# One attention and expert kernel: full-width transposition of row maxima, new queue orders, f32 groups in halves

## The chip, the cores and the metric

The kernel runs on one core of one Trainium2 chip. A core has a matrix engine (TensorE, PE in the profile; PEld is its weight load), VectorE (DVE), ScalarE (ACT), GpSimd (POOL) and SyncE (SP), which here only issues DMAs. Each engine works through its own list in order and waits on semaphores that others raise. The metric is the device time of one execution in microseconds; a comparison takes the median of several.

## The reference

8192 tokens of 256 features pass a layer norm, two windowed attentions (windows of 128 and of 256 tokens, 16 heads of 16 features), their weighted sum, a layer norm, and a residual. Then each token goes to one of 32 experts.

```python
lqs = x @ proj_local
gqs = x @ proj_global
local_out = _sliding_window_attn(lqs, Wl_in, bl_in, Wl_out, bl_out, 128)
global_out = _sliding_window_attn(gqs, Wg_in, bg_in, Wg_out, bg_out, 256)
fused = w[0] * local_out + w[1] * global_out
...
x = x + _layernorm(attention(_layernorm(x)))
...
probs = softmax(xt @ w_router); top1 = argmax(probs)
g, u = buf @ w_gate, buf @ w_up
y = (silu(g) * u) @ w_down
x = x + _layernorm(xt + y[slot] * gate)
```

Inside a window, scores get a mask that adds 1 above the diagonal, and a softmax over the whole window.

## The kernel before

**Windows and steps.** The tokens are 32 windows of 256 rows. A software pipeline of 36 steps runs over them: in step s, window a = s is projected, b = s-1 has the maxima of its score rows taken, c = s-2 has its exponentials and its product with the values, d = s-3 its output projection and norms, f = s-4 its routing. After the steps come the 16 pairs of experts, which the change does not touch.

**Slots.** A step has 24 slots k, 0 to 7 for pairs of heads of the local attention, 8 to 23 for the heads of the global one. In every slot PE makes the scores of unit k of window c (`scores`, L1425 and L1433, with the mask matmul L1428 or L1435) and the row scores of unit k of window b (`row_scores`, L1508 and L1511). ACT takes the exponential of the first (L764), DVE the maximum of the second (L1026). Each kind has two PSUM banks, so PE can be two units ahead of ACT and of DVE. Everything else is put into slots by tables written out by hand, `PE_AT`, `ACT_AT` and `DVE_AT`: a name and the slot in which the engine does it. Within a slot the order is that of the code of `step`.

**The f32 work.** `project` makes p0 to p3 (queries and keys, local and global): four matmuls of 256 columns each in f32, L1471. `project_v` makes v0 and v1, two of 512 columns, L1480. op0 and op1 are the output projection, four matmuls each, L1619. `values` g0 to g3 multiply the exponentials with the values, in column groups of 32 (L1448, L1458). xnT and x2T are f32 transpositions (L1558, L1552). The p, v, x2T, xnT, router (lg, L1573) and counting (cs) results share two banks, PJ, in the order of their slots.

**Splitting.** ACT writes the high bfloat16 part of a projection (`projected_high`, L775), DVE the remainder (L1010), ACT the middle part (mid, L781), POOL the low part (`low_part`, L551). SP copies the parts into `stack` (`spread_local`, L404; `spread_global`, L413), from which the row scores and scores are made.

**Row maxima.** DVE splits the negated maxima of 256 rows and 16 heads into three bfloat16 parts, `mparts`, 48 columns for each of the two halves q of the window. `maxima_T` transposes the halves one after the other with two matmuls (L1527), ACT copies the result to `mT` (L824), and SP puts it into three rows of `stack` (`maxima_in`, L425), where it takes part in the scores. mT_g is the global one, mT_l the local one; the global must be there by slot 8, the local by slot 0 of the next step.

**SP and POOL.** Their lists have no slots; their orders are those of their `step`. SP's list is plain from the rows further down. POOL makes the factors of the layer norms (`inv_std`), the low parts, the scatter of routed rows (`scatter`, two indirect DMAs a step) and sums of 256 rows (x1, L618; `residual`, L557).

## Time and profile before

| | us |
|---|---|
| median of 3 runs (lowest, highest) | 1492.4 (1490.3, 1495.8) |
| the profiled execution, its own time | 1489.7 |
| its span, first to last instruction | 1487.8 |
| PE busy in the span | 1431.8 |
| DVE busy | 1215.1 |
| ACT busy | 875.5 |
| POOL busy | 722.7 |

The profile is of one execution. Its page gives busy times, queues and the costliest groups of instructions; the trace behind it can be asked for a timeline, for waits, and for stretches. Lines (L1471) are those of the kernel before. Matmuls are pipelined, so the start of one to the start of the next is what it holds the engine for; the length given with it is longer. A wait is idle time of an engine, put down to what ended it; "issue" means that nothing the profile shows did.

### The profile page before, as it was taken

Reading aid. Unit: us, or ns where it says so; the run is one execution under the profiler, and the core shown is the slowest. Engines: PE = TensorE matmul, PEld = TensorE weight load, DVE = VectorE, ACT = ScalarE, POOL = GpSimd, SP = SyncE. Lnnn points to the kernel's source line nnn. Section 1 sums busy time; section 2 is a strip of 40 time slices with the busy share of each in tenths; the row PEclk is TensorE's granted clock in tenths of the full one; section 3 lists DMA queues with packets and bytes.
Section 4 is the critical chain, followed back from the end, with each engine's and each line's share of the span. In section 5 each row is a group of like instructions: output and inputs, shape, how many; then the busy total and the mean of one; then the engine's idle time right before and its main releaser. Section 6 shows DMA issues by size and latency. Waiting matters only on the chain. (4 is left out here: it accounts for less than half of the span.)

```text
span 1487.8 us, 38369 instructions
## 1 busy us (share of the span) xinstructions
PE 1431.8 (96%) x13021; PEld 1045.0 (70%) x13021; DVE 1215.1 (82%) x3509; ACT 875.5 (59%) x1907; POOL 722.7 (49%) x1133
## 2 busy tenths in 40 slices
PE   7889999999999999999999999999999888999996
PEld 4566777777777777777777777777777555777774
DVE  6677888888888888888888888888888873788887
ACT  3356767667767676676777767667776542222221
POOL 4113555444554445444445555455554432566666
PEclk9999999999999999999999999999999999999998
DMA  8997666666666766766666666676767413546441
GB/s 146 173 232 195 117 116 112 113 113 115 114 114 111 114 116 115 119 113 113 113 115 112 112 114 115 114 114 113 114 110 107 119 31 113 155 136 200 153 152 55
DMA packets 253411, 183.32 MB, mean 123 GB/s; under 512 B 29446, under 2 KB 251849, under 8 KB 253216
## 3 DMA queue, kind: packets, MB, share of 16 engines
q1 hardware_dynamic: 232976, 165.14, 58.7%
q10 hardware_dynamic: 13328, 12.00, 2.9%
q0 software_dynamic: 6912, 3.73, 1.3%
q8 instruction: 104, 1.70, 0.6%
q14 instruction: 91, 0.75, 0.2%
HBM read 55.78 MB, written 38.04 MB: 63 GB/s over the span
## 5 line engine op out<-in xcount | busy, mean ns | idle before, releaser
L1026 DVE TENSOR_REDUCE mx<-bank 128x2 f32<-128x512 f32 (+1 forms) x768 | 509.0, 671 | 123.3 <-PE bank L1508 100.2
L764 ACT ACTIVATE pt<-bank 128x512 f32<-128x512 f32 x768 | 436.7, 596 | 147.8 <-PE bank L1435 130.3
L1471 PE MATMUL bank<-xnT,weff 128*128 128x256 f32 x1024 | 247.4, 385 | 1.3 <-ACT xnT L856 0.8
L551 POOL TENSOR_TENSOR parts<-rest,parts 128x512 bf16<-128x512 f32 x128 | 149.3, 1166 | 193.0 <-ACT parts L781 193.0
L1471 PEld LDWEIGHTS bank<-xnT,weff 128*128 128x128 f32 x1024 | 186.9, 191 | 26.6 <-ACT xnT L856 1.0
L1511 PE MATMUL bank<-stack 96*128 96x256 bf16 x1024 | 197.0, 273 | 7.1 <-DVE mx L1026 6.9
L1433 PE MATMUL bank<-stack 128*128 128x256 bf16 x1024 | 195.8, 272 | 1.9 <-ACT pt L764 1.4
L1511 PEld LDWEIGHTS bank<-stack 96*128 96x128 bf16 x1024 | 85.5, 97 | 93.9 <-issue 48.3
L775 ACT ACTIVATE parts<-bank,bqk 128x256 bf16<-128x256 f32 x256 | 106.6, 468 | 66.4 <-PE bank L1471 64.0
L1662 PE MATMUL bank<-eT,ew 128*128 128x320 f32 x512 | 143.3, 433 | 0.8 <-ACT eT L898 0.8
L1435 PE MATMUL bank<-tri,identb 128*128 128x226 bf16 x512 | 133.2, 260 | 0.0
L1458 PE MATMUL bank<-pt,v_pad 128*32 128x256 f32 x2048 | 123.8, 382 | 0.8 <-ACT pt L764 0.8
L1662 PEld LDWEIGHTS bank<-eT,ew 128*128 128x128 f32 x512 | 95.9, 190 | 37.7 <-issue 1.4
L1480 PE MATMUL bank<-weff,xnT 128*128 128x512 f32 x256 | 121.2, 596 | 0.9 <-DVE base L1118 0.9
L1010 DVE SCALAR_TENSOR_TENSOR rest<-bank,bqk,parts 128x256 f32<-128x256 f32 x256 | 108.7, 465 | 11.1 <-ACT parts L775 11.0
L1619 PE MATMUL bank<-wo,OnT 128*128 128x256 f32 x496 | 117.5, 380 | 0.0
L1433 PEld LDWEIGHTS bank<-stack 128*128 128x128 bf16 x1024 | 93.8, 97 | 23.9 <-ACT pt L764 9.9
L527 POOL TENSOR_TENSOR ve<-mv,eps 128x2 f32<-128x2 f32 x128 | 25.9, 203 | 171.2 <-DVE mv L947 168.7
L1425 PE MATMUL bank<-stack 128*128 128x128 bf16 x1024 | 100.0, 220 | 6.4 <-ACT pt L764 6.4
L907 ACT ACTIVATE sg<-bank 128x320 f32<-128x320 f32 x64 | 28.0, 437 | 132.7 <-PE bank L1662 132.7
L1508 PE MATMUL bank<-stack 96*128 96x128 bf16 x1024 | 100.2, 220 | 5.4 <-issue 4.7
L557 POOL TENSOR_TENSOR obuf<-obuf,xrow 128x512 f32<-128x512 f32 x32 | 40.5, 1266 | 125.9 <-ACT obuf L814 125.9
(169 smaller groups left out, 2722.9 us busy)
## 6 DMA issues: line engine op xcount, KB each, us to landing
stack<-parts SPq DMA_DIRECT2D x384, 128.0 KB, 4.7
stack<-parts SPq DMA_DIRECT2D x768, 64.0 KB, 2.9
slots_scratch<-zeros ACTq DMA_DIRECT2D x16, 650.0 KB, 5.4
xr<-x SPq DMA_DIRECT2D x32, 256.0 KB
out<-obuf SPq DMA_DIRECT2D x32, 256.0 KB, 3.3
ew<-w_gate SPq DMA_DIRECT2D x32, 256.0 KB, 4.2
ew<-w_up SPq DMA_DIRECT2D x32, 256.0 KB, 4.9
ew<-w_down SPq DMA_DIRECT2D x32, 256.0 KB, 4.4
```

The lines of the kernel that those rows point to most:

```text
L551: pool.tensor_tensor(parts[:, j, 2, :], rest[:, j % 2, :], parts[:, j, 1, :], ALU.subtract).then_inc(lo_ready, 1)
L764: act.activation(pt[:, u % PTR, :], S2[u % 2][:, :], ACT.Exp).then_inc(p_ready, 1)
L1010: last = dve.scalar_tensor_tensor(rest[:, j % 2, cols], pj_bank(f"p{j}")[:, cols], bqk[:, b, 2 * qk + t:2 * qk + t + 1], parts[:, j, 0, co ...
L1026: dve.reduce_max(dst, src, AX.X).then_inc(s1_read, 1)
L1433: pe.matmul(bank[:, kb * WIN:(kb + 1) * WIN], k_stack(par, 1, u - LU, kb * P, P), q_stack(par, 1, u - LU, 0, WIN), start=(kb == 0), stop=F ...
L1435: last = pe.matmul(masked, identb[:, :], tri[:, 0:GLO_COLS].unsqueeze(1).to_broadcast([P, 2, GLO_COLS]), start=False, stop=True)
L1458: last = pe.matmul(PV[32 * h4:32 * h4 + 32, half * WIN:(half + 1) * WIN], v_pad[:, par, kb, 1, 8 * (g - 2) + 4 * half + h4, :], pt[:, (u0 ...
L1471: last = pe.matmul(bank[:, t * WIN:(t + 1) * WIN], weff[:, b, c, qk * D + t * P:qk * D + (t + 1) * P], xnT[:, par, c, :], start=(c == 0), ...
L1480: last = pe.matmul(pj_bank(f"v{q}")[:, :], xnT[:, par, c, q * P:(q + 1) * P], weff[:, :, c, 2 * D:3 * D], start=(c == 0), stop=(c == 1))
L1511: last = pe.matmul(bank[:, n * WIN:(n + 1) * WIN], q_stack(par, 1, u - LU, n * P, P, NPART), k_stack(par, 1, u - LU, 0, WIN, NPART), start ...
L1619: last = pe.matmul(TR[:, q * D:(q + 1) * D], OnT[:, n // 2, n % 2, q * P:(q + 1) * P], wo[:, n, :], start=(n == 0), stop=(n == 3))
L1662: last = pe.matmul(banks[2 + 2 * m + n][:, 0:CAP], ew[:, e % 3, n, c, m * P:(m + 1) * P], eT[:, p % 2, c, e % 2 * CAP:(e % 2 + 1) * CAP], ...
```

## The change

Five things are changed.

1. `mparts` becomes a view of `mcols`, a tile of 128 columns of which 96 are used (both halves q), the rest zero from one memset on DVE. `maxima_T` is one transposition with 128 columns of weights. `mT` has 96 rows of 128 columns, and `maxima_in` puts it into `stack` with two DMAs, one for each half.
2. p0 to p3, v0, v1, op0 and op1 are each issued in two halves, in the slots of the table `HALVES`. x2T goes from slot 3 to 4, cs from 14 to 12, p1 from 5 to 10 and 11, and the tables of ACT and DVE follow.
3. SP's list: `xr` and `xw` first, the global maxima between the two global copies of the second half, the local maxima behind both local copies.
4. POOL's list: the scatter of a window comes one step later, low_part(1) behind the factors of the first norm of d, low_part(3) ahead of the sum for x1.
5. In step 1, 11 instead of 18 filler matmuls (`keep_warm`).

```diff
-        mparts = sb("mparts", [P, 2, 2, 3, NH], bf16)
-        mT = sb("mT", [48, 2, WIN], bf16)
+        mcols = sb("mcols", [P, 2, P], bf16)
+        mparts = mcols[:, :, 0:MROWS].rearrange("p b (q r h) -> p b q r h", q=2, h=NH)
+        mT = sb("mT", [MROWS, 2, P], bf16)
...
-        PE_AT = {"xnT": 0, "p0": 2, "x2T": 3, "mT_g": 4, "p1": 5, "lg": 5, "op0": 7, "op1": 9, "p2": 11, "cs": 14, "mT_l": 13, "p3": 15, "v0": 17, "v1": 20, "g3": 1, "g0": 5, "g1": 12, "g2": 18}
+        HALVES = {"p0": (2, 3), "op0": (6, 7), "op1": (8, 9), "p1": (10, 11), "p2": (13, 14), "p3": (15, 16), "v0": (17, 19), "v1": (20, 21)}
+        PE_AT = {"xnT": 0, "g3": 1, "x2T": 4, "mT_g": 4, "g0": 5, "lg": 5, "g1": 12, "cs": 12, "mT_l": 13, "g2": 18,
+                 **{name: halves[0] for name, halves in HALVES.items()}}
...
-                sp.dma_start(stack[NPART:KROWS, par, b, 0, :, :, :].rearrange("r h t n -> r (h t) n"), mT[:, b, :]
-                             ).then_inc(m_in[b], 16)
+                for q in range(2):
+                    sp.dma_start(stack[NPART:KROWS, par, b, 0, :, :, q * P:(q + 1) * P].rearrange("r h t n -> r (h t) n"),
+                                 mT[q * MROWS // 2:(q + 1) * MROWS // 2, b, :]).then_inc(m_in[b], 16)
...
                     inv_std_again(f, par)
+                    if num(s) <= LATE and exists(back(f)):
+                        scatter(back(f), 1 - par)
...
-                if f and (num(s) < LATE or num(s) == NW + 3):
+                if num(s) == NW + 3:
                     scatter(f, par)
-                if num(s) == NW + 3:
                     residual(f, par)
+                if a:
+                    low_part(3, a)
...
-            def project(j, a, s, par):
+            def project(j, t, a, s, par):
...
-                for t in range(2):
-                    for c in range(2):
-                        last = pe.matmul(bank[:, t * WIN:(t + 1) * WIN], weff[:, b, c, qk * D + t * P:qk * D + (t + 1) * P],
-                                         xnT[:, par, c, :], start=(c == 0), stop=(c == 1))
-                last.then_inc(pj_full, 1)
+                    last = pe.matmul(bank[:, t * WIN:(t + 1) * WIN], weff[:, b, c, qk * D + t * P:qk * D + (t + 1) * P],
+                                     xnT[:, par, c, :], start=(c == 0), stop=(c == 1))
+                if t == 1:
+                    last.then_inc(pj_full, 1)
...
-                trb = TR[:, :].bitcast(bf16)
-                for q in range(2):
-                    last = pe.transpose(trb[0:48, q * P:(q + 1) * P], mparts[:, b, q, :, :].rearrange("p r h -> p (r h)"), identb[:, :])
-                last.then_inc(mT_full[b], 1)
+                pe.transpose(TR[:, 0:P // 2].bitcast(bf16), mcols[:, b, :], identb[:, :]).then_inc(mT_full[b], 1)
...
-                    if num(s) == 1 and 2 <= k < 20:
+                    if num(s) == 1 and k in (1, 4, 5, 6, 7, 8, 9, 12, 18, 22, 23):
                         keep_warm(1)
```

PE, slots 3 to 5 of a step before, from the x2T transpositions (`ident,xn`) on to p1 (`xnT,weff`); the lines of the changed kernel are some eight higher:

```order
L1552 MATMUL bank<-ident,xn 128x128 x4
L1508 MATMUL bank<-stack 128x128 x4
L1425 MATMUL bank<-stack 128x128 x4
L1428 MATMUL bank<-tri,identb 128x4x98
L1527 MATMUL bank<-identb,mparts 48x128 x2
L1508 MATMUL bank<-stack 128x128 x4
L1425 MATMUL bank<-stack 128x128 x4
L1428 MATMUL bank<-tri,identb 128x4x98
L1448 MATMUL bank<-pt,v_pad 32x128 x16
L1573 MATMUL bank<-xn2T,wr 32x64 x8
L1471 MATMUL bank<-xnT,weff 128x256 x4
```

The same place now, from the second half of p0 on:

```order
L1479 MATMUL bank<-xnT,weff 128x256 x2
L1518 MATMUL bank<-stack 128x128 x4
L1433 MATMUL bank<-stack 128x128 x4
L1436 MATMUL bank<-tri,identb 128x4x98
L1559 MATMUL bank<-ident,xn 128x128 x4
L1535 MATMUL bank<-identb,mcols 128x128
L1518 MATMUL bank<-stack 128x128 x4
L1433 MATMUL bank<-stack 128x128 x4
L1436 MATMUL bank<-tri,identb 128x4x98
L1456 MATMUL bank<-pt,v_pad 32x128 x16
L1580 MATMUL bank<-xn2T,wr 32x64 x8
L1518 MATMUL bank<-stack 128x128 x4
```

x2T has moved next to the transposition of the global maxima, which is one instruction, and p1 has left slot 5.

ACT before, from slot 17 (mid3, `parts<-rest`, and v0, `v_pad`) over the norm for the next window (`xn<-xw`) and v1 to the exponential (`pt`) of slot 23:

```order
L781 ACTIVATE parts<-rest 128x512
L787 ACTIVATE v_pad<-bank 128x32x16
L764 ACTIVATE pt<-bank 128x512
L794 ACTIVATE xn<-xw,mr,rstd 128x256 x2
L764 ACTIVATE pt<-bank 128x512 x2
L787 ACTIVATE v_pad<-bank 128x32x16
L764 ACTIVATE pt<-bank 128x512 x2
L794 ACTIVATE ybuf<-ybuf,mr,rstd 128x256 x2
L764 ACTIVATE pt<-bank 128x512 x2
L856 ACTIVATE xnT<-bank 128x512
```

The same place now, from mid2 on:

```order
L788 ACTIVATE parts<-rest 128x512
L771 ACTIVATE pt<-bank 128x512
L801 ACTIVATE xn<-xw,mr,rstd 128x256 x2
L771 ACTIVATE pt<-bank 128x512
L788 ACTIVATE parts<-rest 128x512
L771 ACTIVATE pt<-bank 128x512
L794 ACTIVATE v_pad<-bank 128x32x16
L771 ACTIVATE pt<-bank 128x512
L794 ACTIVATE v_pad<-bank 128x32x16
L771 ACTIVATE pt<-bank 128x512
L801 ACTIVATE ybuf<-ybuf,mr,rstd 128x256 x2
L771 ACTIVATE pt<-bank 128x512 x2
L863 ACTIVATE xnT<-bank 128x512
```

Of mid3, v0 and v1, only v1 stood behind the norm for the next window; now all three do, with one exponential between each and the next.

SP before, one step from the first global maxima (`mT`) on:

```order
L425 DMA stack<-mT 3x16x256
L413 DMA stack<-parts 16x8x256 x12
L442 DMA xw<-x 128x2x256
L419 DMA out<-obuf 128x2x256
L404 DMA stack<-parts 16x8x512 x6
L425 DMA stack<-mT 3x16x256
L404 DMA stack<-parts 16x8x512 x6
L459 DMA xr<-x 128x2x256
```

SP now, one step from the loads of `xr` and `xw` on:

```order
L440 DMA xr<-x 128x2x256
L445 DMA xw<-x 128x2x256
L417 DMA stack<-parts 16x8x256 x6
L430 DMA stack<-mT 3x16x128 x2
L417 DMA stack<-parts 16x8x256 x6
L423 DMA out<-obuf 128x2x256
L408 DMA stack<-parts 16x8x512 x12
L430 DMA stack<-mT 3x16x128 x2
```

Six copies now stand ahead of the global maxima, and the local maxima stand behind all twelve local copies instead of between them.

## Rows read from the trace of the kernel before

**Rows 1.** the page: span, PE busy, granted clock in 40 slices.
```profile
PE 1431.8 (96%) x13021; PEld 1045.0 (70%) x13021; DVE 1215.1 (82%) x3509; ACT 875.5 (59%) x1907; POOL 722.7 (49%) x1133
...
PEclk9999999999999999999999999999999999999998
```

**Rows 2.** timeline of PE, step marks: start us, us, engine, line, operation.
```profile
136.38 0.27 PE L1558 MATMUL bank<-ident,xn 128*128 128x128 f32 x1
...
1116.74 0.27 PE L1558 MATMUL bank<-ident,xn 128*128 128x128 f32 x1
```

**Rows 3.** timeline of PE, slots 0 to 5 of one step.
```profile
283.38 0.60 PE L1558 MATMUL bank<-ident,xn 128*128 128x128 f32 x4
...
287.19 0.33 PE L1428 MATMUL bank<-tri,identb 128*128 128x392 bf16 x1
287.36 1.89 PE L1471 MATMUL bank<-xnT,weff 128*128 128x256 f32 x8
...
289.70 0.60 PE L1552 MATMUL bank<-ident,xn 128*128 128x128 f32 x4
...
290.58 0.33 PE L1428 MATMUL bank<-tri,identb 128*128 128x392 bf16 x1
290.84 0.29 PE L1527 MATMUL bank<-identb,mparts 128*48 128x128 bf16 x2
291.07 0.40 PE L1508 MATMUL bank<-stack 96*128 96x128 bf16 x4
291.30 0.39 PE L1425 MATMUL bank<-stack 128*128 128x128 bf16 x4
```

**Rows 4.** waits of PEld, 136-1117 us: who for whom, us, times, longest.
```profile
PEld bank L1527 <- issue: 11.2, 54, 0.2
...
PEld bank L1552 <- issue: 4.4, 9, 1.1
```

**Rows 5.** the page and line L1527: durations of weight loads, ns.
```profile
L1433 PEld LDWEIGHTS bank<-stack 128*128 128x128 bf16 x1024 | 93.8, 97 | 23.9 <-ACT pt L764 9.9
...
L1527 PEld LDWEIGHTS bank<-identb,mparts x128: 98/100/103, 46.4 to 1193.0; 128*48 128x48 bf16 x128
```

**Rows 6.** timeline of PE, end of the step, start of the next.
```profile
315.30 1.89 PE L1480 MATMUL bank<-weff,xnT 128*128 128x512 f32 x4
317.03 0.38 PE L1511 MATMUL bank<-stack 96*128 96x256 bf16 x2
...
319.49 0.60 PE L1558 MATMUL bank<-ident,xn 128*128 128x128 f32 x4
319.92 0.39 PE L1508 MATMUL bank<-stack 96*128 96x128 bf16 x4
320.47 0.40 PE L1425 MATMUL bank<-stack 128*128 128x128 bf16 x4 [0.16 <-ACT pt L764]
```

**Rows 7.** timeline of ACT over the same stretch.
```profile
315.44 1.09 ACT L794 ACTIVATE xn<-xw,mr,rstd 128x256 f32<-128x256 f32 x2 [2.19 <-POOL mr L534]
...
318.82 1.11 ACT L794 ACTIVATE ybuf<-ybuf,mr,rstd 128x256 f32<-128x256 f32 x2
319.81 1.10 ACT L764 ACTIVATE pt<-bank 128x512 f32<-128x512 f32 x2
```

**Rows 8.** timeline of SP: the copy of global maxima in the step at 283.38.
```profile
292.36 0.79 SPq L425 DMA_DIRECT2D stack<-mT  x1
```

**Rows 9.** a landing (page, part 6), and a late one, SP and PE.
```profile
stack<-parts SPq DMA_DIRECT2D x768, 64.0 KB, 2.9
...
71.16 0.75 SPq L425 DMA_DIRECT2D stack<-mT  x1
...
76.04 0.39 PE L1433 MATMUL bank<-stack 128*128 128x256 bf16 x2 [0.50 <-DMA stack<-mT]
```

**Rows 10.** timeline of PE: first row maxima of the third step.
```profile
62.31 0.59 PE L1508 MATMUL bank<-stack 96*128 96x128 bf16 x4 [3.04 <-issue]
```

**Rows 11.** timeline of POOL: low_part(2) in the same step.
```profile
311.44 1.17 POOL L551 TENSOR_TENSOR parts<-rest,parts 128x512 bf16<-128x512 f32 x1
```

More of the change, by code:

```diff
@@ L430, in step @@
                 ahead = back(s, -2)
-                if c:
-                    maxima_in(1, c, par)
+                if d:
+                    if exists(back(d, 2)):
+                        wait_alone(sp, x1_ready, nth(back(d, 2), 1))
+                    sp.dma_start(xr[:, 1 - par, :, :], x_w[bass.ds(num(d), 1)].rearrange("w p q f -> (w p) q f")
+                                 ).then_inc(xr_in[1 - par], 16)
+                if a and (ahead[0] is not None or ahead[1] < NW):
+                    wait_alone(sp, xn_ready, nth(a, 1))
+                    sp.dma_start(xw[:, par, :, :], x_w[bass.ds(num(ahead), 1)].rearrange("w p q f -> (w p) q f")
+                                 ).then_inc(x_in[par], 16)
                 if b:
@@ L437, in step @@
                     spread_global(0, 1, b, 1 - par)
+                if c:
+                    maxima_in(1, c, par)
+                if b:
                     spread_global(1, 1, b, 1 - par)
-                if a and (ahead[0] is not None or ahead[1] < NW):
-                    wait_alone(sp, xn_ready, nth(a, 1))
-                    sp.dma_start(xw[:, par, :, :], x_w[bass.ds(num(ahead), 1)].rearrange("w p q f -> (w p) q f")
-                                 ).then_inc(x_in[par], 16)
                 if f and num(s) < NW + 3:
@@ L1617, in step @@
                                 wait(pe, onT_ready[1], d, 2, 1)
-                            for n in range(4):
+                            for n in range(2 * half, 2 * half + 2):
                                 last = pe.matmul(TR[:, q * D:(q + 1) * D], OnT[:, n // 2, n % 2, q * P:(q + 1) * P], wo[:, n, :],
                                                  start=(n == 0), stop=(n == 3))
-                            if q == 1:
+                            if q == 1 and half == 1:
                                 last.then_inc(o_full, 1)
```

68 lines of the change are left out of this document (34 added, 34 removed).

## The prediction

> **What bounds the kernel now.** I read the page first. PE is busy for 96% of the span, at the full granted clock in nearly every slice [rows 1]; DVE with 82% and the others have room. So only what shortens PE's own list, or takes a gap out of it, changes the time. Then the length of a step, from one group of L1558 transpositions (the mark) to the next: 136.38 to 1116.74 are 27 steps [rows 2], 36.31 us each. A quiet one goes from 283.38 [rows 3] to 319.49 [rows 6], 36.11 us. In these 980 of the 1487.8 us PE loses time in three ways.
>
> First, the row maxima. The mask matmul ahead of an ordinary f32 group holds PE for 0.17 us (287.19 to 287.36); ahead of the two transpositions with 48 columns of weights it holds 0.26 us (290.58 to 290.84), and these hold it for 0.23 (290.84 to 291.07) [rows 3]. Four matmuls of 128 columns take 0.23 us together (291.07 to 291.30). PEld has 54 gaps of 0.2 us before L1527, two in each of the 27 steps [rows 4].
>
> Second, the rows for the router. The mean step is 0.20 us longer than the quiet one, and PEld waits before L1552, 9 times and up to 1.1 us [rows 4].
>
> Third, the seam of two steps. Slots 21 to 0 hold little but scores and row maxima, and ACT has a normalisation of 0.99 us (318.82 to 319.81) ahead of the last exponential [rows 7]. PE's L1508 starts at 319.92 and the next L1425 at 320.47 [rows 6]: 0.55 instead of 0.23 us. With small gaps in slots 22 and 23 (0.2 in all) the seam costs some 0.55 us.
>
> **The change, part by part, per step.** *Transposition.* Two uses, each with 0.09 us of gap before it and 0.23 for the pair. One full-width transposition streams 128 columns, a quarter of the 0.23 of four, 0.06 us, and its weights are as wide as its neighbours'. Each use gives 0.09 + 0.23 - 0.06 = 0.26 us, the step 0.53. Bounds per use: 0.08, if the gap stays, and 0.32, if it were free. I take 0.26, since the rows with 128 columns show no gap.
>
> Loading 128 columns takes 97 ns in L1433, and 48 columns take 100 ns in L1527 [rows 5]: the wide load is no dearer. The Trainium skill ("TensorE: Matmul & The Clock Gate", LDWEIGHTS) has the load grow with its columns, columns/1.2 ns, an estimate of 107 against 40 ns: one wide load for two narrow ones would cost 0.03 us more per use, and the sum would be 1.6 us less of a gain. No row here shows that growth.
>
> *f32 groups in halves.* Eight more entries into a group. Entered from a 256-column slot, a group takes 1.73 us (315.30 to 317.03) [rows 6], where its columns alone would take 1.71: 0.01 to 0.02 an entry, +0.1 us. Bounds 0 and 0.2. It buys evenness: of slots with neither f32 nor value work only 22 and 23 are left, so that PE no longer runs ahead of DVE and ACT in pairs elsewhere; there is little of that to win in the quiet step.
>
> *L1552 one slot later.* Now it stands 6.32 us after the mark (289.70) [rows 3]; in slot 4, behind both halves of p0, at 7.2. That covers the usual waits and all but the last 0.2 of the longest: -0.20 us, bounds 0 and -0.20.
>
> *SP.* xr, xw and six copies now go ahead of the global maxima. At no more than 0.79 each they are out 6.3 us into the step, and the maxima are only there later: today they are issued at 292.36 [rows 8], 8.98 after the mark. By my placement (p0 and L1552 ahead of them on ACT, PE's transposition at 7.5) the first half is issued at 8.8 and the second 0.86 later, 9.7. The nearest landing is 2.9 us (64 KB); one of the maxima themselves, in the loaded third step, took from 71.16 to 76.04 [rows 9], 4.9 us. Slot 8, whose scores need them, comes at 7.5 + 0.06 + 0.23 + slot 5 (2.0) + slots 6 and 7 (1.48 each: half of 1.73, and 0.23 + 0.17 + 0.23) = 12.7, two us earlier than now, since p1 has left slot 5. 9.7 + 2.9 = 12.6: covered by 0.1. I add 0.05; bounds 0 and 2.0. The two issues more lie in SP's waits. The local maxima go behind both local copies, and have until the next step.
>
> *POOL.* The scatter goes from before the sum for x1 into the next step, ahead of residual, which waits for ACT anyway; low_part(3) comes ahead of that sum, which waits for ACT's z. Zero; with that cover gone x1 is late and L1552 waits again, at most the 0.20.
>
> *Seam.* Slot 21 now holds v1's second half: ACT can take v1 only 1.4 us into it, then exp 22, z and exp 23 follow: 1.4 + 0.5 + 0.5 + 1.0 + 0.65 = 4.05 us after slot 21 begins. PE needs it at 3.5: slot 21 1.4, slots 22 and 23 0.55 each (1,250 columns, at 512 in 0.23), scores and mask 0.4, transpositions 0.43, row scores 0.23. So 0.55, and 0.05 before scores 0: 0.60 against 0.55 now. The seam is not won: +0.05, bounds -0.55 and +0.3.
>
> Sum: -0.53 + 0.10 - 0.20 + 0.05 + 0.05 = -0.53, a step of 35.8 us. Times 27: -14.3.
>
> *Outside these steps.* The steps before 136 us and the last two have the transposition too, half hidden by waits: -1.5. In the third step PE stands 3.04 us ahead of its first row maxima [rows 10], for local copies that stood behind the local maxima on SP. Now they are ahead, but p1 is made later: -1, bounds -5 and +1. Seven fewer keep_warm matmuls lie in waits: 0; should the clock fall for longer there, +3, the length of that idle stretch. The memset on DVE is hidden by the first loads.
>
> Total -16.8 on the profiled execution's 1489.7 us: 1472.9. The median of the runs shown is 2.7 above that execution: 1475.6. Of the small terms more are bounded on the far side by a gain than by a loss (seam, start), so I round down: **1475 us**.
>
> **Rivals.** *ACT's backlog (slower).* Between the next window's normalisation (L794 xn) and exp 23 ACT now has mid3 and v0 too, 1.0 us more: exp 23 ends 6.0 us after that normalisation starts, where it took 5.0 (315.44 to 320.4 [rows 7]). POOL's factor releases it, 32.06 us after the mark. Its statistics move from slot 16 to 5, so it now waits for low_part(2) alone. That stood at 311.44 [rows 11], 28.06 after the mark, behind y; mid2, its input, goes from slot 14 to 17, and slot 17 begins at 25.8, so I place it at 28, the factor at 30.5. If it is carried along by the three slots (4.2 us), it starts at 32.3 and the factor is there at 34.7. The step then is 35.1 + (34.7 - 29.7) / 2 = 37.6 (half, since the same stall also moves the mark's later work), +35, 1527. It decides from a factor at 32.1 on. For it: today's order hides mid2's age entirely. Against: ACT has free time in slot 17. Chance 0.06.
>
> *Maxima late at slot 8.* Each us of landing over 3.0 costs one a step; at 3.5 the gain is gone, at 4.9 the time is 1492 + 27 x 1.4 = 1530. Against: SP's queue is idle before them. Chance 0.04 for that, 0.06 for half the gain, 1484.
>
> *The gap belongs to the waits, not to the width.* L1527 waits for two semaphores. Then 0.18 less per use, 0.36 x 29 = +10, 1485. Against: p0's L1471 at 287.36 also has two waits and no gap. Chance 0.10.
>
> *The seam and the start go too.* A step of 35.2 and 3 us at the start: 1475 - 16 - 3 = 1456. Chance 0.12.
>
> *As summed:* 1475, own range 1467 to 1483. Chance 0.62.
>
> **Numbers.** 0.5% of 1492.4 is 7.5 us, about what a measurement of this kernel tells from no change; faster means under 1484.9. Faster: 0.62 + 0.12 + half of the 0.16 near 1484 = 0.82; slower 0.08, because part of the two slow cases ends near the old time; same 0.10. The range leaves out the slow cases and the far part of the seam case, under 0.2: 1457 to 1489.
>
> **What would show it.** Right: mask to row scores around the transposition 0.23 us instead of 0.49, no PEld gap there; steps of 35.8, L1552 never waiting; the stall before the second scores still near 0.5. Wrong: a DMA wait before the first global scores; L794 xn over 32 us after the mark; a wait of the third projection (slot 13) for DVE's remainder of p1, which I place 0.2 us ahead of it; half clock for longer in the third step.

## The result, and the profile after

| | before | after |
|---|---|---|
| median, us (lowest, highest) | 1494.3 (1486.6, 1496.0) | 1485.1 (1483.7, 1486.9) |
| span of the profiled execution | 1487.8 | 1483.6 |
| first mark and fifth mark, at | 13.9, 136.4 | 14.5, 149.2 |
| fifth mark to the 32nd, 27 steps | 980.4 | 964.8 |
| from there to the end | 371.1 | 369.5 |

The ratio is 0.995, 95% interval 0.994 to 0.996. So the change gives about 0.5%, less than half of the 1.2% that was forecast. The two spans differ by 4.2 us, and the last three rows say where: 15.6 us won in the steady steps, 12.9 lost up to the fifth mark, 1.6 won behind. A profile is of one execution: that of the kernel before took 1489.7 us, 4.6 less than its median, that of the changed kernel 1485.6, its median, so the spans differ by less than the medians; how much of the 12.9 us a typical pair of executions loses is not shown. Steps are counted from 1; the mark of a step is its first transposition of `xn`, now L1565. (The expectations of e1 and e8 below call the mark at 136.4 or 149.2 us that of the sixth step; it is the fifth.)

The page of the kernel after, PE and the granted clock, in answer to [rows 1]:

```profile
PE 1422.0 (96%) x12950; PEld 1034.5 (70%) x12950; DVE 1261.4 (85%) x3510; ACT 890.2 (60%) x1907; POOL 712.5 (48%) x1133
...
PEclk9889999999999999999999999999999999999998
```

The timeline of PE at the two marks ([rows 2]; start us, us, engine, line, operation), then the slots 3 and 4 of one step with the new transposition ([rows 3]):

```profile
149.25 0.60 PE L1565 MATMUL bank<-ident,xn 128*128 128x128 f32 x4
...
298.95 0.33 PE L1436 MATMUL bank<-tri,identb 128*128 128x392 bf16 x1
299.12 0.60 PE L1559 MATMUL bank<-ident,xn 128*128 128x128 f32 x4
299.56 0.22 PE L1535 MATMUL bank<-identb,mcols 128*128 128x128 bf16 x1
299.61 0.39 PE L1518 MATMUL bank<-stack 96*128 96x128 bf16 x4
...
1114.06 0.60 PE L1565 MATMUL bank<-ident,xn 128*128 128x128 f32 x4
```

All 27 steps between the marks take 35.73 us (to 0.01), where the quiet step before took 36.11 and the mean 36.31. The transposition holds PE for 0.05 us, and there is no gap ahead of it. Waits of PEld from the fifth mark to the 32nd (who for whom: us, times, longest), in answer to [rows 4]:

```profile
PEld bank L1518 <- issue: 11.1, 27, 0.4
PEld bank L1433 <- ACT pt L771: 9.0, 27, 0.3
PEld bank L1479 <- DVE rest L1018: 6.3, 27, 0.2
```

L1535 and L1559 (x2T) wait nowhere in this stretch. New is the third row: in every step the third projection waits 0.24 us in slot 13 for VectorE's remainder of the second. The seam is still there: on PE the scores behind the second row scores wait as in [rows 6]; on ACT the norm of `ybuf` still stands ahead of the exponential ([rows 7]), and the norm for the next window starts 30.6 us after the mark at 292.19.

```profile
328.36 0.39 PE L1518 MATMUL bank<-stack 96*128 96x128 bf16 x4
328.91 0.40 PE L1433 MATMUL bank<-stack 128*128 128x128 bf16 x4 [0.16 <-ACT pt L771]
```
```profile
322.79 1.09 ACT L801 ACTIVATE xn<-xw,mr,rstd 128x256 f32<-128x256 f32 x2 [2.13 <-POOL mr L539]
...
327.29 1.08 ACT L801 ACTIVATE ybuf<-ybuf,mr,rstd 128x256 f32<-128x256 f32 x2
328.27 1.07 ACT L771 ACTIVATE pt<-bank 128x512 f32<-128x512 f32 x2
```

The global maxima are issued 8.55 us after the mark, and the scores that need them start, unhindered, 12.56 us after it ([rows 8]; SP, then PE):

```profile
300.74 1.57 SPq L430 DMA_DIRECT2D stack<-mT  x2
...
304.75 0.38 PE L1441 MATMUL bank<-stack 128*128 128x256 bf16 x2
```

The loss is at the start. From the first mark to the fifth PE stands idle for 22.0 of 134.8 us, where it was 12.3 of 122.5. Timeline of PE, its long waits in the first three steps, in answer to [rows 9, 10]:

```profile
27.41 2.78 PE L1479 MATMUL bank<-xnT,weff 128*128 128x256 f32 x8 [2.70 <-ACT weff L752]
...
51.19 1.13 PE L1479 MATMUL bank<-xnT,weff 128*128 128x256 f32 x4 [1.18 <-DVE rest L1018]
...
69.21 0.59 PE L1433 MATMUL bank<-stack 128*128 128x128 bf16 x4 [6.54 <-DMA stack<-mT]
...
85.16 0.61 PE L1441 MATMUL bank<-stack 128*128 128x256 bf16 x2 [5.57 <-DMA stack<-mT]
...
96.03 1.42 PE L1479 MATMUL bank<-xnT,weff 128*128 128x256 f32 x4 [2.52 <-DVE rest L1018]
```

The granted clock is at half (1.2 GHz) in five stretches of 3.4 to 6.8 us among these waits, up to 100 us; before it was there only from 61.5 to 68.3. The copy waited for at 69 us stands on SP's list behind all twelve local copies and lands some 10 us after its issue. Timeline of SP:

```profile
50.72 8.16 SPq L408 DMA_DIRECT2D stack<-parts  x12
58.99 1.66 SPq L430 DMA_DIRECT2D stack<-mT  x2
```

Before, it was issued at 50.26, between the two sixes, and landed after 6.4.

### The profile page after: what moved, and what is told of

Its sections match the earlier page's. It is cut to its first block and busy times, and to the rows that moved or that the text cites. A ratio compares the mean times of both kernels' runs of the same rounds, so it can differ in the third digit from the quotient of the medians.

```text
span 1483.6 us, 38292 instructions
## 1 busy us (share of the span) xinstructions
PE 1422.0 (96%) x12950; PEld 1034.5 (70%) x12950; DVE 1261.4 (85%) x3510; ACT 890.2 (60%) x1907; POOL 712.5 (48%) x1133
## 5 line engine op out<-in xcount | busy, mean ns | idle before, releaser
L1034 DVE TENSOR_REDUCE mx<-bank 128x2 f32<-128x512 f32 (+1 forms) x768 | 518.7, 679 | 89.4 <-PE bank L1518 45.8
L771 ACT ACTIVATE pt<-bank 128x512 f32<-128x512 f32 x768 | 449.3, 594 | 182.3 <-PE bank L1443 139.3
L1479 PE MATMUL bank<-xnT,weff 128*128 128x256 f32 x1024 | 271.7, 389 | 7.2 <-DVE rest L1018 3.7
L1479 PEld LDWEIGHTS bank<-xnT,weff 128*128 128x128 f32 x1024 | 180.2, 192 | 31.4 <-DVE rest L1018 10.8
L1521 PEld LDWEIGHTS bank<-stack 96*128 96x128 bf16 x1024 | 91.7, 99 | 133.8 <-issue 88.4
L782 ACT ACTIVATE parts<-bank,bqk 128x256 bf16<-128x256 f32 x256 | 107.5, 471 | 42.4 <-PE bank L1479 37.7
L1489 PE MATMUL bank<-weff,xnT 128*128 128x512 f32 x256 | 132.3, 598 | 0.0
L1628 PE MATMUL bank<-wo,OnT 128*128 128x256 f32 x496 | 128.0, 380 | 0.0
L1466 PE MATMUL bank<-pt,v_pad 128*32 128x256 f32 x2048 | 123.8, 382 | 0.8 <-ACT pt L771 0.8
L1441 PEld LDWEIGHTS bank<-stack 128*128 128x128 bf16 x1024 | 97.5, 97 | 23.2 <-DMA stack<-mT 6.1
L1518 PEld LDWEIGHTS bank<-stack 96*128 96x128 bf16 x1024 | 72.6, 97 | 38.4 <-issue 13.3
```

The source lines that it names most:

```text
L771: act.activation(pt[:, u % PTR, :], S2[u % 2][:, :], ACT.Exp).then_inc(p_ready, 1)
L1034: dve.reduce_max(dst, src, AX.X).then_inc(s1_read, 1)
L1441: pe.matmul(bank[:, kb * WIN:(kb + 1) * WIN], k_stack(par, 1, u - LU, kb * P, P), q_stack(par, 1, u - LU, 0, WIN), start=(kb == 0), stop=F ...
L1466: last = pe.matmul(PV[32 * h4:32 * h4 + 32, half * WIN:(half + 1) * WIN], v_pad[:, par, kb, 1, 8 * (g - 2) + 4 * half + h4, :], pt[:, (u0 ...
L1479: last = pe.matmul(bank[:, t * WIN:(t + 1) * WIN], weff[:, b, c, qk * D + t * P:qk * D + (t + 1) * P], xnT[:, par, c, :], start=(c == 0), ...
L1489: last = pe.matmul(pj_bank(f"v{q}")[:, :], xnT[:, par, c, q * P:(q + 1) * P], weff[:, :, c, 2 * D:3 * D], start=(c == 0), stop=(c == 1))
```

## The experiments

Each kernel was timed beside the kernel before, whose median in those comparisons was 1492.4 to 1492.9. The marks of steps 2 to 6 tell how a start went; the last column is the length of the steps behind.

| kernel | median, us | ratio (interval) | marks 2 to 6, us | steps, us |
|---|---|---|---|---|
| before | | | 30.3, 58.7, 101.2, 136.4, 175.0 | 36.1 to 36.7 |
| after | 1485.1 | 0.995 (0.994 to 0.996) | 34.4, 69.9, 114.6, 149.2, 185.0 | 35.73 |
| e7, narrow pair made wide | 1490.8 | 0.999 (0.997 to 1.001) | 31, 60, 103, 138, 178 | 35.68 to 37.5 |
| e6, transposition alone | 1518.6 | 1.018 (1.015 to 1.021) | 31, 60, 103, 138, 180 | 36.0 to 38.9 |
| e8, SP's list alone | 1487.6 | 0.997 (0.995 to 0.998) | 30.4, 64.1, 107.9, 142.9, 179.0 | 36.10 |
| e10, after, SP's old order | 1523.9 | 1.020 (1.019 to 1.022) | 33.6, 63.0, 113.5, 148.8, 188.6 | mean 37.0 |
| e1, the same, steps 1 to 4 | 1488.9 | 0.997 (0.996 to 0.999) | 34.4, 63.1, 111.1, 146.7, 186.7 | 35.73 |
| e4, e1 with the spare rows and 18 fillers | 1485.3 | 0.994 (0.992 to 0.996) | 30.0, 60.3, 110.3, 146.0, 184.5 | 35.73 |
| e2, spare rows | 1482.8 | 0.993 (0.991 to 0.996) | 30.1, 65.6, 111.2, 146.4, 182.1 | 35.73 |
| e5, z in slot 23 | 1492.0 | 1.000 (0.998 to 1.001) | 34.2, 69.7, 114.5, 150.0, 185.7 | 35.78 |
| e11, statistics later | 1479.2 | 0.991 (0.989 to 0.993) | 33.4, 68.6, 112.8, 147.9, 183.4 | 35.52 |
| e9, clears later | 1485.9 | 0.995 (0.993 to 0.997) | 34.6, 69.6, 107.7, 142.1, 185.5 | 35.73 |
| e13, local maxima first in step 2 | 1484.1 | 0.994 (0.992 to 0.996) | 33.3, 62.5, 112.8, 147.5, 183.2 | 35.73 |
| e14, spare rows and bias | 1480.4 | 0.991 (0.990 to 0.993) | 31.0, 67.2, 109.1, 144.1, 179.8 | 35.73 |
| e18, the two and the statistics | 1473.4 | 0.987 (0.985 to 0.990) | 30.5, 66.1, 108.5, 143.3, 178.8 | 35.52 |
| e17, the same, clears moved | 1473.2 | 0.987 (0.985 to 0.990) | 31.4, 66.6, 103.2, 139.0, 177.2 | 35.52 |

### The steady step

**The width of the transposition.** In the kernel before, the pair stays a pair, but each has 128 columns of weights.

```diff
-        mparts = sb("mparts", [P, 2, 2, 3, NH], bf16)
+        mcols = sb("mcols", [P, 2, 2, P], bf16)
+        mparts = mcols[:, :, :, 0:48].rearrange("p b q (r h) -> p b q r h", h=NH)
...
-                    last = pe.transpose(trb[0:48, q * P:(q + 1) * P], mparts[:, b, q, :, :].rearrange("p r h -> p (r h)"), identb[:, :])
+                    last = pe.transpose(trb[:, q * P:(q + 1) * P], mcols[:, b, q, :], identb[:, :])
```

> The kernel before, with two transpositions as before, but each with 128 columns of weights (48 used, the rest zero); one copy into stack as before. Theory, width: the gap of 0.09 us before the pair goes and the pair takes 0.11 instead of 0.23 us, 0.4 us a step, 11 to 12 us in all, about 1482. Rival, waits or the number of transpositions: no change, 1492 to 1495.

No wait of PEld before the transposition is left, with the same two semaphores, so the gap came with the narrow weights. The pair itself now holds PE for 0.10 us where it held it for 0.23. The quiet step fell from 36.11 to 35.68 us. But most of that did not reach the time: from 460 us on the steps grow to as much as 37.5. What grows is seen on Pool, in the sum that needs `xr`, the second copy of the input. The whole change to the transposition, in the kernel before with its SP list, is worse.

```diff
-                sp.dma_start(stack[NPART:KROWS, par, b, 0, :, :, :].rearrange("r h t n -> r (h t) n"), mT[:, b, :]
-                             ).then_inc(m_in[b], 16)
+                for q in range(2):
+                    sp.dma_start(stack[NPART:KROWS, par, b, 0, :, :, q * P:(q + 1) * P].rearrange("r h t n -> r (h t) n"),
+                                 mT[q * MROWS // 2:(q + 1) * MROWS // 2, b, :]).then_inc(m_in[b], 16)
...
+                pe.transpose(TR[:, 0:P // 2].bitcast(bf16), mcols[:, b, :], identb[:, :]).then_inc(mT_full[b], 1)
```

> The kernel before with the first part of the change alone: 96 rows of maxima in one transposition with 128 columns of weights, two copies into stack; tables and queue orders are those before. Theory, that the gap belongs to the width: 0.26 us per use, 0.53 a step, no gap of PEld before the transposition, quiet steps of 35.6 us and the time 13 to 16 us under that before, about 1480. Rival, that the gap belongs to the two waits: 0.08 us per use, about 5 us in all, 1489.

It is 26 us slower than the kernel before. Groups of POOL over the whole span (busy us, mean ns | idle before, and what ended it), of the kernel before, of e7 and of e6:

```profile
L618 POOL TENSOR_TENSOR xrow<-ybuf,xr 128x512 f32<-128x512 f32 x30 | 38.3, 1275 | 15.2 <-DMA xr<-x 14.0
```
```profile
L619 POOL TENSOR_TENSOR xrow<-ybuf,xr 128x512 f32<-128x512 f32 x30 | 38.3, 1277 | 22.7 <-DMA xr<-x 21.8
```
```profile
L621 POOL TENSOR_TENSOR xrow<-ybuf,xr 128x512 f32<-128x512 f32 x30 | 38.4, 1279 | 53.1 <-DMA xr<-x 53.0
```

SP's old order asks for `xr` last in a step. A shorter step leaves less time for it, and the two copies of a transposed tile hold SP for 1.57 us where the one held it for 0.79, twice a step. The sum waits for `xr`; ACT's norm, the transposition of `xn2` and PE wait for the sum: in e6 PE stands before x2T for 23.0 us in all (`ACT xn`), in e7 for 7.7, in the kernel before for 4.3. That it is SP's order that matters is shown by the next two runs; e6 with the new list was not run.

**SP's list.** Alone in the kernel before, and undone in the kernel after (the list as a whole; these are some of its lines):

```diff
-                if c:
-                    maxima_in(1, c, par)
                 if b:
...
+                if d:
+                    if exists(back(d, 2)):
+                        wait_alone(sp, x1_ready, nth(back(d, 2), 1))
+                    sp.dma_start(xr[:, 1 - par, :, :], x_w[bass.ds(num(d), 1)].rearrange("w p q f -> (w p) q f")
+                                 ).then_inc(xr_in[1 - par], 16)
...
+                if c:
+                    maxima_in(1, c, par)
```

> The kernel before with SP's new order alone. Theory A: the loss of the start shows without the rest of the change: PE waits for the maxima's copy at the end of the second step and in the third, the sixth mark is 4 to 8 us later than 136.4, and the steps after it are unchanged at 36.1 to 36.7, so the time is 1498 to 1502. Theory B: within 1 us of before.

> The kernel after with the order of the sync engine's list from the kernel before, in every step. Theory A (the new list is what lets the shorter step stand: in the list before, the residual input is asked for last, it lands late where steps are short, and Pool's residual, ScalarE's row norm and the transposition of xn2 follow it): many steps take over 36.1 us, waits of POOL L618-like rows for the DMA of xr sum to over 20 us, and the median is 1495 to 1515. Theory B (the move of the transposition of xn2 to slot 4 alone took the drift away): every step from the sixth on is 35.7 us, the start is as in the run with the old order in the first four steps, and the median is 1486 to 1489.

Groups of POOL in e8 and in e10:

```profile
L618 POOL TENSOR_TENSOR xrow<-ybuf,xr 128x512 f32<-128x512 f32 x30 | 38.2, 1272 | 5.0 <-ACT ybuf L794 2.9
```
```profile
L627 POOL TENSOR_TENSOR xrow<-ybuf,xr 128x512 f32<-128x512 f32 x30 | 38.3, 1278 | 99.0 <-DMA xr<-x 96.4 <-ACT ybuf L801 2.6
```

With the new list the waits for `xr` are gone and every step of e8 takes 36.10 us, with x2T still in slot 3. Without it POOL in the kernel after waits 96 us for `xr`, and the time is 39 us more, although x2T stands in slot 4: PE no longer waits there, but elsewhere, longest for ACT's exponentials. I had expected e8 to be slower than before, and it is 4.9 us faster. The kernel before pays 2.6 us in its fifth step (38.67) and 2.8 more in eight later ones, both gone in e8. The profiled execution of e8, with its fifth mark 6.5 us late, took 1492.5 us and is the slowest of ten; the others took 1485.1 to 1489.3, so a typical start of e8 loses less than that. So the new list is worth little to the old step, and is what makes the short one possible.

**VectorE's list at slot 12.** The statistics of the attention output go behind the remainder of p1:

```diff
-                    if d and k == at["f"] + 1:
+                    if d and k == at["f"] + 2:
                         wait(dve, f_ready, d)
                         stats(1, fbuf, d)
-                    if d and k == at["f"] + 2:
+                    if d and k == at["f"] + 3:
                         moments(1, d)
```

> The kernel after with one change: VectorE takes the statistics of the attention output (0.66 us) one slot later, behind the remainder of the second projection instead of ahead of it, and their moments one slot later too. Theory A (PE's third projection in slot 13 waits 0.24 us in every step for that remainder, because VectorE has no idle time from slot 7 on): the wait goes, steps of 35.5 us instead of 35.73, and the median is 1478 to 1480. Theory B (VectorE is the bound of the slots 8 to 14 as a whole, so the time comes back as a wait of the local scores for their maxima): steps stay at 35.7 us, rows of the scores waiting for mx appear in slots 13 to 15, and the median is 1484 to 1486.

The timeline of DVE in the kernel after, then in e11:

```profile
310.47 0.74 DVE L947 BATCH_NORM_STATS2 bst<-fbuf 128x6 f32<-128x256 f32 x2
311.13 0.67 DVE L1034 TENSOR_REDUCE mx<-bank 128x2 f32<-128x512 f32 x1
311.72 0.86 DVE L1018 SCALAR_TENSOR_TENSOR rest<-bank,bqk,parts 128x256 f32<-128x256 f32 x2
```
```profile
308.42 0.69 DVE L1034 TENSOR_REDUCE mx<-bank 128x2 f32<-128x512 f32 x1
309.07 0.88 DVE L1018 SCALAR_TENSOR_TENSOR rest<-bank,bqk,parts 128x256 f32<-128x256 f32 x2
309.86 0.74 DVE L947 BATCH_NORM_STATS2 bst<-fbuf 128x6 f32<-128x256 f32 x2
```

The wait of L1479 is gone, the step is 35.52 us, and the time is 5.9 us less than after's: theory A. What DVE has to do was not the bound here, only its order at one place.

**The seam.** The norm of `ybuf` (z) behind the last exponential instead of ahead of it:

```diff
-        ACT_AT = {... "norm0": 18, "mid3": 19, "v0": 20, "v1": 21, "z": 22}
+        ACT_AT = {... "norm0": 18, "mid3": 19, "v0": 20, "v1": 21, "z": 23}
```

> The changed kernel, but ACT makes z (the normalisation ahead of x1) in slot 23, behind the last exponential, instead of in slot 22 ahead of it. Theory, that the seam is ACT's order: the stall of 0.34 us before PE's second scores goes, and most of 0.2 us in slots 22 and 23 stays, the step falls from 35.73 to about 35.4 us and the time by 8 to 10 us, to 1475 to 1477; x1 is half a microsecond later and the router's transposition, which had 1.3 us to spare, does not wait. Rival, that the router's chain takes it back: the step stays at 35.7 with a wait before L1559.

A miss. Timeline of PE in one step of e5: the stall behind the mark is gone, and there is one ahead of the scores that start 6.6 us after it.

```profile
472.25 0.60 PE L1565 MATMUL bank<-ident,xn 128*128 128x128 f32 x4
472.68 0.39 PE L1518 MATMUL bank<-stack 96*128 96x128 bf16 x4
472.91 0.39 PE L1433 MATMUL bank<-stack 128*128 128x128 bf16 x4
...
478.23 0.39 PE L1518 MATMUL bank<-stack 96*128 96x128 bf16 x4
478.83 0.40 PE L1433 MATMUL bank<-stack 128*128 128x128 bf16 x4 [0.21 <-ACT pt L771]
```

The cause is the chain behind z and no backlog of ACT, which stands idle for 2.5 us before the norm of the rows for the router. Timeline of ACT in the kernel after (mark at 292.19), then in e5 (mark at 472.25):

```profile
296.58 1.09 ACT L807 ACTIVATE xn<-xrow 128x256 f32<-128x256 f32 x2 [2.00 <-POOL xrow L539]
```
```profile
477.20 1.09 ACT L807 ACTIVATE xn<-xrow 128x256 f32<-128x256 f32 x2 [2.51 <-POOL xrow L539]
```

POOL's sum needs z, its factor needs the sum, and this norm needs the factor: it starts 4.95 us after the mark instead of 4.39, and the exponentials that PE's next scores wait for stand behind it. So the rival had the right chain, though it put the wait at L1559. The step is 0.05 us longer, and behind the 32nd mark the kernel takes 372.5 instead of 369.5 us.

### The start

**First attempts.** SP's old order in the first four steps, the last spare rows on DVE in slot 13 instead of 8 of the first step, and 18 fillers as before:

```diff
+            def one(s, par):
+                (first_steps if num(s) < 4 else step)(s, par)
```
```diff
-                    if num(s) == 0 and k in (2, 4, 8):
-                        spare_rows(*{2: (1, 0), 4: (0, 1), 8: (1, 1)}[k])
+                    if num(s) == 0 and k in (2, 4, 13):
+                        spare_rows(*{2: (1, 0), 4: (0, 1), 13: (1, 1)}[k])
```
```diff
-                    if num(s) == 1 and k in (1, 4, 5, 6, 7, 8, 9, 12, 18, 22, 23):
+                    if num(s) == 1 and 2 <= k < 20:
```

> The changed kernel, but SP works through steps 0 to 3 in the order of the kernel before (global maxima first, local maxima between the two local copies), and in the new order from step 4 on. Theory A, that the new SP order is what makes the start longer: PE's waits for the copy of the maxima, 6.5 us at the end of the second step and 5.6 us in the third, mostly go, the mark of the sixth step (149.2 us in the changed kernel, 136.4 before) comes 6 to 9 us earlier, and the time is near 1477 us. Theory B, that the fewer filler matmuls and the slower clock they bring are the cause: the waits shrink little and the time stays at 1484 to 1486.

> The changed kernel, but in step 0 DVE writes the last two spare rows in slot 13 instead of slot 8, so behind the remainder of p1 and not ahead of it. Theory A holds that this order is the second part of the loss: PE's wait of 2.7 us for the folded weights before p2 goes, and with it a stretch at half clock; the second mark comes 3 to 4 us earlier and, since SP's list then starts earlier too, 2 to 4 us reach the end: 1481 to 1483 us. Theory B: nothing beyond the clock, under 1 us.

> The changed kernel with the 18 filler matmuls of step 1 in slots 2 to 19, as before. Theory A: PE waits for DMAs at the end of the second step, so fillers in its slots change under 1 us: 1484 to 1486. Theory B, the fillers: the stretches at half clock between 28 and 100 us go and the time falls by 4 to 8 us, to 1477 to 1481.

e2 did what was expected, 2.3 us. The spare rows stood ahead of the remainder of p1, which now comes later, and the folded weights behind it; the wait at 27 us falls to 0.47. The fillers change nothing: 1485.8 (ratio 0.995). e1 is a miss. The third mark comes 6.8 us earlier, but the next step takes 48.0 instead of 44.7 us, and the fifth 40.0 instead of 35.7 (late `xr` again). The three together (e4) gave 1485.3, where 1473 to 1476 was expected. It says this much: with SP's old order in the first steps, the spare rows moved and the old fillers, the fifth mark is still 9.6 us later than before. In its third step PE still waits 4.4 us for the copy of the global maxima and 2.5 for the remainder of p1. That points to the new tables of the halves, by which p1 comes later and slot 8 earlier in a step; no run has them alone.

**What stands beside the copies.** The stretches of the kernel after (stretch, its us, busy us and instructions of PE, PEld, DVE, ACT and POOL, granted clock, DMA share, GB/s) in the start and in a steady step:

```profile
66.00:82.00 16.00, 10.32 (x117) 8.62 (x117) 8.27 (x21) 6.66 (x13) 1.16 (x1) 0.79 1.17 198
82.00:102.00 20.00, 14.31 (x95) 10.55 (x96) 10.22 (x27) 7.14 (x14) 1.15 (x1) 0.74 1.11 277
450.00:486.00 36.00, 35.84 (x370) 26.50 (x369) 32.94 (x94) 26.28 (x57) 17.81 (x31) 1.00 0.74 114
```

The same stretches of the start in the kernel before:

```profile
66.00:82.00 16.00, 14.38 (x139) 11.05 (x141) 9.99 (x23) 8.55 (x18) 2.31 (x2) 0.93 0.98 275
82.00:102.00 20.00, 17.82 (x160) 11.86 (x153) 15.82 (x39) 12.56 (x25) 3.47 (x6) 1.00 1.02 206
```

The DMA engines are full in the start, and were so before the change; what is new is how long PE waits for single copies there. Among what they carry are, in the third and fourth step, 16 clears of the slot buffer, issued by ACT (the DMA part of a page, from 45 to 105 us, which has the eight of the third step):

```profile
slots_scratch<-zeros ACTq DMA_DIRECT2D x8, 650.0 KB, 10.2
```

One experiment moves the clears by a step, one puts the local maxima of the second step where they stood before:

```diff
-                    if s[0] is None and s[1] in (2, 3) and k < 16 and k % 2 == 1:
-                        zero_slots((s[1] - 2) * 8 + k // 2)
+                    if s[0] is None and s[1] in (3, 4) and k < 16 and k % 2 == 1:
+                        zero_slots((s[1] - 3) * 8 + k // 2)
```
```diff
                     spread_local(0, a, par)
+                if b and num(s) == 1:
+                    maxima_in(0, b, 1 - par)
+                if a:
                     spread_local(1, a, par)
-                if b:
+                if b and num(s) != 1:
                     maxima_in(0, b, 1 - par)
```

> The kernel after with one change: the sixteen clears of the slot buffer (650 KB each) are issued in the fourth and fifth step instead of the third and fourth. Theory A (the start is lost because the copies of the maxima queue behind full DMA engines, and the clears keep them full from the third step on; DMA share 1.1 in 82 to 102 us): the wait for the maxima at 85 us (5.6 us) falls to under 2 us, the third step takes 40 us instead of 44.7, the mark of the sixth step comes 3 to 5 us earlier, and the median is 1480 to 1482. Theory B (the copies wait only for the twelve spread copies ahead of them in the same queue): the clears take no part, the wait stays at 5 to 6 us and the median at 1485. A third: moved into the fifth step they collide with the spreads there, and 2 to 4 us come back as waits between 150 and 190 us; the median is then 1484 to 1487. The wait of 6.5 us at 69 us lies ahead of the clears and stays in every case.

> The kernel after with one change: in the second step alone the copy of the local maxima is issued ahead of the second six local spread copies, where it stood before. Theory A (the 6.5 us wait at 69 us comes from the place behind twelve copies, and what follows is a wait of its own): the wait falls to under 1 us, the mark of the third step comes 5 to 6 us earlier (64 instead of 69.9), the third step stays at 44 to 46 us, and the median is 1479 to 1481. Theory B (the first steps are bound by the DMA engines, so what is asked for earlier lands in front of the same backlog): the mark of the third step comes earlier too, but the third step grows by 3 us or more through a longer wait for the global maxima, and the median is 1483 to 1486.

The timeline of PE in e9, then in e13:

```profile
159.67 0.61 PE L1441 MATMUL bank<-stack 128*128 128x256 bf16 x2 [4.87 <-DMA stack<-mT]
```
```profile
62.10 0.38 PE L1436 MATMUL bank<-stack 128*128 128x128 bf16 x4 [1.41 <-DMA stack<-mT]
68.07 0.59 PE L1521 MATMUL bank<-stack 96*128 96x128 bf16 x4 [4.99 <-issue]
83.75 0.61 PE L1444 MATMUL bank<-stack 128*128 128x256 bf16 x2 [5.00 <-DMA stack<-mT]
```

In e9 the wait for the global maxima in the third step is gone and the step takes 38.0 us, 6.7 less; in the fifth it is there, and that step takes 43.4, 7.7 more. In e13 the third mark is 7.4 us earlier (1.1 of it was there by the second), and PE then stands 5 us ahead of its row maxima, as before the change ([rows 10]), which I take for the local copies that went behind. The wait for the global maxima behind it is 5.0 us, no longer than in the kernel after (5.6), so the rival of e13 had the size and not the place. In both runs what is asked for earlier puts off something else.

A third placing had six clears early in the second step, where the share was 0.4 to 0.5, and five each in slots 9 to 17 of the fourth and fifth:

> The kernel after with one change: the sixteen clears of the slot buffer are issued where the trace shows DMA engines with room: six in the first slots of the second step (34 to 44 us, share 0.4 to 0.5), five each in slots 9 to 17 of the fourth and fifth step, behind the copy of the global maxima. In the run with all of them in the first sixteen slots of the fourth and fifth step the third step took 38.0 instead of 44.7 us, and the fifth 43.4 instead of 35.7, both by the wait for the global maxima. Theory A (a clear delays a maxima copy only if it is issued within a few us of it): the third step keeps 38 us, the fourth and fifth stay under 36.5, and the median is 1478 to 1480. Theory B (the clears cost their DMA time wherever they stand): the time comes back in the second or fifth step, median 1484 to 1487.

It took 1487.4 us (ratio 0.997, 0.995 to 0.998), 2 us more than after: theory B. The fourth and fifth step stayed short (34.4 and 35.7), but in the second PE waited for a local copy (timeline of PE, e15):

```profile
55.27 0.58 PE L1523 MATMUL bank<-stack 96*128 96x256 bf16 x2 [9.10 <-DMA stack<-parts]
```

**VectorE's fold of the output bias.** In the third step it stands in slot 12, since the change together with p1's remainder and ahead of it.

```diff
-                    if s[0] is None and s[1] == 2 and k == 12:
+                    if s[0] is None and s[1] == 2 and k == 14:
                         out_bias()
```

> The kernel after with two changes: the last spare rows in slot 13 of the first step (alone 2.3 us), and VectorE's fold of the output bias in slot 14 of the third step instead of slot 12, where it now stands ahead of the remainder of the second projection (PE waits 2.52 us for that remainder at 96 us, at half clock). If that fold is the cause: the wait goes to under 0.3 us, the third step takes 41 to 42.5 us, and the median is 1479.5 to 1481. If the remainder is late for another reason (ScalarE's part of it): the wait stays and the median is 1482.8.

The wait at 96 us is gone, the third step takes 41.9 us, and the time is 2.4 us less than with the spare rows alone.

**Versions that beat both.** The three moves on VectorE's list, and the same with the clears behind the global maxima (six in slots 10 to 20 of the third step, five each in slots 9 to 17 of the two behind):

> The kernel after with the three moves on VectorE's list alone (spare rows, bias, statistics), clears as in after. 1480.4 was measured for the first two, 1479.2 for the third: if they add up, 1474 to 1475.

> The kernel after with the last spare rows in slot 13 of the first step, the fold of the output bias in slot 14 of the third step, the statistics of the attention output behind the remainder of the second projection, and the clears of the slot buffer behind the copy of the global maxima: six in slots 10 to 20 of the third step, five each in slots 9 to 17 of the fourth and fifth. If a clear delays only what is issued after it within a few us: the wait of 5.6 us for the global maxima in the third step goes, nothing comes back, and the median is 1468 to 1471, 4 to 6 us under the next kernel. If the first steps are bound by the DMA engines as a whole: as the next kernel, 1473 to 1476.

The three moves add up: 1473.4, 1.3% faster than the kernel before and 0.8% than after. The clears are worth nothing again: the third step takes 36.6 instead of 42.4 us, and the three behind it 112.0 (35.8, 38.1, 38.1) where they took 105.8 (34.8, 35.5, 35.5). Waits for the maxima had come back (timeline of PE, e17):

```profile
154.20 0.39 PE L1443 MATMUL bank<-stack 128*128 128x256 bf16 x2 [2.43 <-DMA stack<-mT]
...
192.29 0.39 PE L1443 MATMUL bank<-stack 128*128 128x256 bf16 x2 [2.40 <-DMA stack<-mT]
```

A run with the moves on VectorE's list other than the bias and all clears in the fourth and fifth step gave 1477.7, and one with those three moves, the local maxima first and the clears as in e15 gave 1477.1, where 1462 was expected if all added up.

## Why the prediction was wrong

The forecast was 1475 us; the time was 1485: inside the wide range and on the right side, but outside the own range of the summed case (1467 to 1483), with less than half of the gain. One rival, that the gap belongs to the waits, had 1485; its number was met by chance, since e7 refutes its cause. By the steps of the prediction:

- **Transposition, -0.53 a step.** Right. From the mask matmul to the row scores behind the transposition it is 0.66 us now with 0.44 of x2T in it (298.95 to 299.61), so 0.22, where 0.49 was; two uses give 0.54. e7 shows that 0.43 of it comes from the width alone, with the pair kept (the gap 0.09 and the pair 0.13 per use), so one transposition in place of two is worth the last 0.1.
- **Halves +0.10, maxima at slot 8 +0.05, seam +0.05.** Together with the transposition they gave 35.78 for a quiet step, and 35.73 is there. The copy is issued 8.55 us after the mark (placed at 8.8) and needed at 12.56 (12.7), and nothing waits. But the parts are not all as put: 0.24 of the 35.73 is the wait in slot 13. I had the remainder 0.2 us ahead of it; it is late by that. The statistics in slot 11 stood ahead of it on a VectorE with no idle time, which I had not counted. All else together came out 0.3 us lower than I had put it, so that the sum for a step came out near is in part luck. The halves took what was put down for them or less: two of 0.86 us for one group of 1.72 among matmuls of 128 columns, two of 0.88 for 1.74 among those of 256.
- **L1552 one slot later, -0.20.** The size was right and the cause was not. The waits came from the late `xr`, and SP's list takes them away (e8: 36.10 with x2T in its old slot); the slot alone does not (in e10 PE waits elsewhere instead, and the mean step is 37.0). That the number came out is luck. I had costed that list only for what it puts ahead of the maxima, at nothing. It was the edit without which the kernel is 2% slower than before. Besides, nearly half of these 0.20 us (2.6 of 5.4 us in 27 steps) lay in one step, the fifth.
- **Outside these steps, -2.5.** This is the step that failed. The end is 1.6 us shorter; the start was put at -1 with bounds of -5 and +1, and costs 12.9 (9.7 of it is idle time of PE between the first and the fifth mark, 2.6 more busy time there, at a mean granted clock of 0.91 instead of 0.97, and 0.6 lies ahead of the first mark). The words "the local maxima go behind both local copies, and have until the next step" hold for a step of 35.7 us in which the copy lands 7 us after its issue (316.0 to 323.2, needed at 328.9); the second step was 28.4 us long, and there it took 10. Of the 12.9, e14 shows 5 for two neighbours on VectorE's list (spare rows, bias) that p1's remainder was moved behind. The share of SP's list is not settled: it costs up to 6.5 us in the kernel before (e8, in its slowest execution), but in the changed kernel the old order in the first steps brings the fifth mark only 2.5 us forward (e1), and in every step 0.5 (e10), since PE then waits for other copies. Three marks of warning were on my list (a DMA wait before the first global scores, half clock, slot 13), and of these only the clock had a price in the start (+3).
- **The rivals.** ACT's backlog did not come: the factor is there 30.6 us after the mark, placed at 30.5. Nor did the wait for the maxima at slot 8 in a steady step. The seam was not won, which was forecast, and is not to be had by moving z (e5).

In numbers: 27 steps were to give 14.3 us and gave 15.6; all else was to give 2.5 and cost 11.3.

What stays open: most of the rest of the 12.9 us (with all three moves on VectorE's list the fifth mark is still 6.9 us later than before, e18); which of the copies the DMA engines could do without there; SP's old order in the first steps puts 3 to 4 us back into the fifth, and that was not tried without it. The halves and Pool's list were not run alone.

## What to carry to other kernels

Work out the start and the end apart from the steady step: a copy that is there over 5 us before it is needed in a steady step comes 6.5 us late in a first step that is 7 us shorter, and an operation moved by five slots lands behind the one-time work that stands in those slots. When a step gets shorter, ask of each transfer at the end of a queue's list whether it still lands in time, since the gain of one edit can hang on another that is worth nothing by itself (the transposition holds PE for 0.54 us less a step, and costs 26 us in the whole without SP's list). Where all DMA engines were full, moving a transfer moved the wait, in four placings of the clears and the maxima. Where an engine without idle time is waited for at one place, changing the order there can pay with no work taken out: three such moves gave 11.7 us.

## What the runs showed of the hardware

A weight load of 48 columns takes as long as one of 128: 98 to 103 ns [rows 5] and now 97 to 98 (line L1535, its weight loads in the steady steps). The Trainium skill ("TensorE: Matmul & The Clock Gate", LDWEIGHTS) lets the load grow with its columns; the trace does not show that here, and the sum went by the trace.

```profile
L1535 PEld LDWEIGHTS bank<-identb,mcols x54: 97/98/98, 156.5 to 1099.5; 128*128 128x128 bf16 x54
```

What does cost is narrow weights among wide ones: 0.09 us ahead of the first of two matmuls with 48 columns of weights after one with 128, and 0.23 us for the two, where in e7, with 128 columns, the gap is gone and the two hold PE for 0.10; PEld has the same short wait twice a step each ahead of L1456 and L1466, whose weights have 32. The first two copies of 24 KB landed 6.4 and 4.8 us after their issue in the start before, and two of 12 KB together 10 us behind twelve others; in the steady step, issued 3 us after the six copies ahead of them, two of 12 KB were there 3.1 us after the first issue. Two DMA issues hold SP for 1.57 us where one holds it for 0.79.
